# First attention of a four-stage block: scores computed a second time with the keys on the partitions

## The chip, the cores and the metric

The kernel runs on one core of a Trainium2 chip. The core has five engines with queues of their own: PE (TensorE, matrix products and transposes through the array), VectorE (DVE), ScalarE (ACT), GpSimd (POOL) and SyncE (SP), which here only starts DMAs. The metric is the device time of one execution in microseconds, as the median of the runs shown; less is better.

## The reference, cut to what matters

The input `x` is 64 sequences of 64 tokens of 256 features. Four stages follow each other, each on the layer-normalised sum so far: a cross attention (32 heads of 8 features, rotary positions), a feed-forward layer, a second cross attention, and a layer of experts. Only the first is touched:

```python
q = (x @ Wq).reshape(b, n, 32, 8)
k, v = split(ctx @ Wkv, 2)              # 32 heads of 8 each
q, k = apply_axial_rope(q, pos), apply_axial_rope(k, pos)
logits = einsum('bqhd,bkhd->bhqk', q, k) / sqrt(8)
w = softmax(logits)                     # over the 64 keys of a sequence
attn = einsum('bhqk,bkhd->bqhd', w, v)
x = x + attn.reshape(b, n, 256) @ Wout + bout
```

## The kernel before

`attention0` (from L82) works on 32 tiles of 128 tokens; a tile is two sequences. Each engine runs its own program of steps; semaphores tie them together. `steps` (L189) calls `even(t)` and then `odd(t)` on every engine for t from -3 to 34; the middle tiles run in a hardware loop of two tiles per turn. Inside one step an engine works on several tiles at once: PE stacks and scores tile t, transposes the probabilities of t or t-1, weighs the values of t-1 or t-2, projects the output of t-3 and the inputs of t+2. A queue runs strictly in the order written, so a step that waits holds all behind it.

One tile goes this way. Inputs: VectorE scales the row (`normalise`, L489), PE transposes it (L220), ScalarE copies it out (L361), PE makes queries and keys (L229, L230) and the values (L240). Positions: VectorE makes two products (L498, L502), GpSimd adds them (L604). For accuracy a number is carried as an fp16 pair: ScalarE writes the rounded part (`high_heads`, L377), GpSimd the rest (`low_heads`, L610); a head's query takes four groups of eight in `halves` (high, high, low, low), its key (high, low, high, low), so that a product over 32 rows gives all four combinations.

The 32 heads are done in two halves of 16. For a half, PE stacks the heads (`stack_heads`, eight fp16 transposes, L255) into the bank `b_s`, ScalarE copies the queries out (L383) and VectorE the keys (L509), and PE forms the scores into the same bank, now with the query token on the partition (L269: 32 products, each 32 rows by 64 columns). VectorE takes the maximum over the keys (L515) and subtracts it on the way to memory (L518). ScalarE takes the exponential (L387). PE transposes the probabilities in fp32 (L279, eight per half) so that keys lie on the partitions; ScalarE copies them out whole (L392) and rounded (L396), GpSimd writes the rest (L616). PE weighs the values (L288, 24 products of 128 rows with 36 columns per half, a pair of heads in one); a column of ones beside the values gives the denominators. VectorE divides (L534, L540), each in two instructions over 64 partitions. PE transposes the result (L297) and projects it (L306); VectorE adds the residual (L547).

PE's steps stand in this order. Even: stacking (t, first half), inputs of t+2, scores, output transposes of t-3, weighing (t-2, second half), output projection of t-3, transposes of the probabilities (t-1, second half). Odd: stacking (t, second half), values, scores, projections of t+2, weighing (t-1, first half), transposes (t, first half). The stacking of one half waits until the subtraction of the half before has emptied `b_s`.

Of the kernel before, what the change touches and what calls it, by code (L numbers as in the profile page):

```python
# [9 lines left out]
F16 = mybir.dt.float16  # L10
# [6 lines left out]
P = 128  # L17
# [61 lines left out]
OW = 2 * 2 * (HD0 + 1)  # L79


def attention0(nc, io, shared, T):  # L82
# [5 lines left out]
    with ExitStack() as stack:  # L88
# [4 lines left out]
        wv_raw = sb("a_wv_raw", [P, D])  # L93
        wv = sb("a_wv", [P, 2, D // 2])
        wout = sb("a_wout", [P, HALVES, D])
# [7 lines left out]
        lnv = sb("a_lnv", [P, T])  # L103
        ctx_tok = sb("a_ctx", [P, 2, CD])
# [7 lines left out]
        qst = [sb(f"a_q{h}", [P, GL, P], F16) for h in range(HALVES)]  # L112
        kst = [sb(f"a_k{h}", [P, GL, P], F16) for h in range(HALVES)]
        mx = sb("a_mx", [P, HALVES, HH])
        prob = sb("a_prob", [P, HALVES, HH, SEQ])
        probT = sb("a_probT", [P, HALVES, 2, PAIRS, P], F16)
        probT_f = sb("a_probT_f", [P, HALVES, PAIRS * P])
        vbd = sb("a_vbd", [P, 2, 2, HALVES * PAIRS, 2, 2, HD0 + 1], F16)
        id16 = sb("a_id16", [P, P], F16)
        rden = sb("a_rden", [P, HALVES, PAIRS, 2])  # L120
        attn = sb("a_attn", [P, 2, HALVES, PAIRS, 2, HD0])
        attnT = sb("a_attnT", [P, HALVES, P])
# [3 lines left out]
        b_pT = ps("b_pT", (P, 2 * BANK))  # L126

        names = ("w_in", "wv_in", "wo_in", "ident_in", "eps_set", "first_stats", "first_mv", "lnv_done", "pos_in", "wv_set", "zeroed", "ang1", "ang2", "ang3", "trig_done", "table_set",
                 "rstd_done", "xln_done", "xT_done", "xT_used", "v_done", "v_used", "qk_done", "rot_mul",
                 "rot_add", "rot_hi", "rot_split", "st_done", "q_used", "k_used", "s_front", "s_done", "max_done", "sub_done",  # L130
                 "exp_done", "pT_done", "pT_used", "o_done", "rden_done", "o_used", "aT_done", "aT_used",
                 "w_done", "bout_added", "res_done", "stat_done", "mv_done", "v_high", "pT_whole", "pT_high", "id16_set")
# [7 lines left out]
        def rotated(slot, qk):  # L140

            pattern = ("p h (r c) d -> p r h c d", "p h (c r) d -> p r h c d")[qk]
            parts = halves[:, slot, qk, :, :, :].rearrange(pattern, r=2)
            return rot[:, qk * H0:(qk + 1) * H0, :].unsqueeze(2).broadcast_to([P, H0, 2, HD0]), parts[:, 0], parts[:, 1]

        parts_of_heads = [[rotated(slot, qk) for qk in range(2)] for slot in range(2)]
        AHEAD, BEHIND = 3, 3

        @block.sync
        def _(sp):  # L150
# [16 lines left out]
            sp.dma_start(wv_raw[:, :], io["L0_xattn_Wkv"][:, D:2 * D]).then_inc(s["wv_in"], 16)  # L167
# [4 lines left out]
            for p4 in range(2):  # L172
                for p2 in range(2):
                    for p0 in range(2):
                        for hp in range(2):
                            at = 64 * p4 + 32 * p2 + 16 * p0 + 8 * hp
                            row = 64 * p0 + 32 * hp + 16 * p2 + 8 * p4
                            src = io["L0_xattn_Wout"].rearrange("(h r) n -> r h n", h=HALVES)[row:row + HD0]
                            sp.dma_start(wout[at:at + HD0, :, :], src).then_inc(s["wo_in"], 16)
# [32 lines left out]
        def _(pe):  # L212
# [19 lines left out]
            def project_values(t, slot):  # L232
                if is_first(t):
                    have(pe, s["wv_set"], 1)
                have(pe, s["aT_used"], t - 2)
                have(pe, s["res_done"], t - 2)
                cT = xcT[:, slot, KD * P:KD * P + P]
                for b in range(2):
                    for hp in range(2):
                        mm = pe.matmul(b_vo[hp * SEQ:(hp + 1) * SEQ, b * P:(b + 1) * P], cT[:, b * SEQ:(b + 1) * SEQ],  # L240
                                       wv[:, hp, :], start=True, stop=True)
                mm.then_inc(s["v_done"], 1)

            def stack_heads(t, slot, h):
# [5 lines left out]
                have(pe, s["sub_done"], 2 * t + h)  # L250
# [7 lines left out]
            def scores(t, h):  # L258
                n = 2 * t + h + 1
                have(pe, s["q_used"], n)  # L260
                have(pe, s["k_used"], n)
                for j in range(4):
                    if j >= 2:
                        have(pe, s["s_front"], 2 * (n - 1) + j - 1)
                    for g in range(GL):
                        for b in range(2):
                            at = (j % 2) * BANK + (j // 2) * GL * SEQ + g * SEQ
                            seq = slice(b * SEQ, (b + 1) * SEQ)
                            mm = pe.matmul(b_s[seq, at:at + SEQ], qst[h][32 * j:32 * j + 32, g, seq],  # L269
                                           kst[h][32 * j:32 * j + 32, g, seq], start=True, stop=True)  # L270
                    if j < 2:
                        mm.then_inc(s["s_front"], 1)
                mm.then_inc(s["s_done"], 1)

            def transpose_probs(t, h):
# [1781 lines left out]
```

## Time and profile before

| | |
|---|---|
| runs, us | 1823.2, 1824.87, 1828.46 (median 1824.87) |
| profiled execution, us | 1822.66, span 1820.8 |
| PE, VectorE, ScalarE, GpSimd busy, share of the span | 91%, 70%, 59%, 29% |
| mean granted TensorE clock | 0.971 |

The profiled execution is read throughout. Its times are from the span's start. PEld is PE's loading of a stationary operand, which overlaps its products; "x8" behind a row is the number of instructions merged into it. The first attention takes the time up to 436 us, where the next stage sends its first DMA.

### The profile page before, as it was taken

How to read it: one execution, taken by the hardware profiler on the slowest of the kernel's cores; microseconds unless marked ns; L12 is line 12 of the kernel's file. 1: busy time of each engine (PE TensorE's matmuls, PEld its weight loads, DVE VectorE, ACT ScalarE, POOL GpSimd, SP SyncE). 2: the span in 40 equal slices, each digit the busy share in tenths (PEclk: the TensorE clock that was granted, in tenths of full speed). 3: DMA queues.
4: the chain of work that ended last, by engine and by line, in shares of the span. 5: the costliest groups of instructions: out<-in, count | busy, mean ns of one | idle time of the engine just before them, and what ended most of it. 6: DMA issues, size and time to landing. Idle time of an engine off the chain costs nothing. (4 is left out here: it accounts for less than half of the span.)

```text
span 1820.8 us, 43782 instructions
## 1 busy us (share of the span) xinstructions
PE 1660.9 (91%) x15290; PEld 1365.5 (75%) x15290; DVE 1283.0 (70%) x2638; ACT 1065.9 (59%) x2303; POOL 522.3 (29%) x501
## 2 busy tenths in 40 slices
PE   4788888887899999869999999999999999989998
PEld 3666666665688888748888888888888888868665
DVE  5999999995634443467877778787778787766333
ACT  3677777774322322357777777777777777656222
POOL 2666776672300000011111111111111111116566
PEclk9899999997899999989999999999999999999999
DMA  5000000001300000050000000000000000013442
GB/s 170 6 7 6 4 6 6 6 2 51 139 1 0 0 0 0 7 169 16 14 9 14 14 14 14 14 7 14 14 14 14 14 7 15 7 36 136 139 120 81
DMA packets 68030, 59.69 MB, mean 33 GB/s; under 512 B 16762, under 2 KB 63998, under 8 KB 67328
## 3 DMA queue, kind: packets, MB, share of 16 engines
q1 hardware_dynamic: 62688, 46.26, 8.9%
q0 software_dynamic: 5280, 12.61, 2.1%
q8 instruction: 38, 0.62, 0.1%
q14 instruction: 24, 0.20, 0.0%
HBM read 42.03 MB, written 18.65 MB: 33 GB/s over the span
## 5 line engine op out<-in xcount | busy, mean ns | idle before, releaser
L1439 POOL TENSOR_TENSOR c_pn<-c_prob,c_rden 128x256 f32<-128x256 f32 x128 | 78.6, 614 | 644.6 <-DVE c_rden L1385 644.6
L1256 PE MATMUL c_b_out<-c_wm,c_pc 128*128 128x256 f32 x1536 | 215.5, 289 | 0.1
L1364 DVE TENSOR_REDUCE c_ssq<-c_sq 128x4 f32<-128x512 f32 x256 | 169.5, 680 | 52.6 <-ACT c_sq L1295 42.8
L1206 PE MATMUL c_b_q<-c_wq,c_xT 128*128 128x512 f32 x768 | 202.6, 399 | 0.0
L1256 PEld LDWEIGHTS c_b_out<-c_wm,c_pc 128*128 128x128 f32 x1536 | 189.9, 188 | 11.8 <-issue 0.2
L1206 PEld LDWEIGHTS c_b_q<-c_wq,c_xT 128*128 128x128 f32 x768 | 146.0, 190 | 35.6
L1308 ACT ACTIVATE c_qkT<-c_b_t,c_gain 128x512 f32<-128x512 f32 x128 | 88.0, 688 | 107.7 <-PE c_b_t L1217 107.7
L841 ACT ACTIVATE b_sg<-b_gate 128x512 f32<-128x512 f32 x64 | 38.3, 598 | 191.4 <-PE b_gate L779 191.2
L616 POOL TENSOR_TENSOR a_probT<-a_probT_f,a_probT 128x1024 f16<-128x1024 f32 x64 | 136.6, 2135 | 11.7 <-ACT a_probT L396 11.7
L1217 PE MATMUL c_b_t<-ident_sb,c_qk 128*128 128x128 f32 x1024 | 133.8, 273 | 5.7 <-DVE c_qk L1369 5.6
L1382 DVE TENSOR_REDUCE c_den<-c_prob 128x4 f32<-128x256 f32 x128 | 53.8, 420 | 102.1 <-ACT c_prob L1316 102.1
L1200 PE MATMUL c_b_k<-c_wk,c_xT 128*128 128x512 f32 x384 | 122.2, 426 | 2.2 <-POOL c_xT L1434 2.2
L1217 PEld LDWEIGHTS c_b_t<-ident_sb,c_qk 128*128 128x128 f32 x1024 | 114.6, 141 | 7.9 <-DVE c_qk L1369 7.9
L1295 ACT ACTIVATE c_sq<-c_b_q 128x512 f32<-128x512 f32 x128 | 76.4, 597 | 73.4 <-PE c_b_q L1206 73.4
L921 DVE TENSOR_TENSOR b_hid<-b_up,b_sg 128x512 f32<-128x512 f32 x64 | 44.2, 691 | 89.8 <-PE b_up L779 79.1
L1226 PEld LDWEIGHTS c_b_s<-c_qkT 128*64 128x64 f32 x2048 | 70.2, 137 | 47.6 <-issue 46.7
L1300 ACT ACTIVATE c_lns<-c_ssq,eps_col 128x4 f32<-128x4 f32 x256 | 75.4, 295 | 35.6 <-DVE c_ssq L1364 32.0
L392 ACT COPY a_probT_f<-b_pT 128x1024 f32<-128x1024 f32 x64 | 64.5, 1009 | 50.8 <-PE b_pT L279 50.8
L1247 PE MATMUL c_b_pc<-c_probT,c_ctx_k 64*128 64x128 f32 x1024 | 91.6, 298 | 1.4 <-ACT c_probT L1321 1.4
L1390 DVE TENSOR_TENSOR c_pc<-c_b_pc,c_pc 128x512 fp32r<-128x512 f32 x128 | 87.2, 681 | 3.7 <-ACT c_pc L1326 3.7
L1226 PE MATMUL c_b_s<-c_qkT 128*64 128x64 f32 x2048 | 87.8, 228 | 0.6 <-ACT c_qkT L1312 0.6
L1369 DVE TENSOR_TENSOR c_qk<-c_b_k,c_inv 128x512 f32<-128x512 f32 x128 | 87.8, 686 | 0.5
(289 smaller groups left out, 4262.5 us busy)
## 6 DMA issues: line engine op xcount, KB each, us to landing
expert_rows_in<-blank_row SPq DMA_DIRECT2D x39, 128.5 KB, 2.7
d_ring<-expert_rows_in SPq DMA_DIRECT2D x39, 128.5 KB, 2.3
x_sb<-in_x SPq DMA_DIRECT2D x4, 1024.0 KB, 8.8
c_ctx_k<-in_ctx SPq DMA_DIRECT2D x64, 64.0 KB, 2.3
token_base<-x_sb SPq DMA_DIRECT2D x8, 512.0 KB, 3.0
a_ctx<-in_ctx SPq DMA_DIRECT2D x32, 64.0 KB, 1.8
next_weights<-in_L_xattn_Wo SPq DMA_DIRECT2D x1, 2048.0 KB, 8.5
next_weights<-in_L_xattn_Wq SPq DMA_DIRECT2D x1, 2048.0 KB, 12.8
```

Source lines behind the costliest of these rows:

```text
L616: pool.tensor_tensor(probT[:, h, 1, :, :].rearrange("p i n -> p (i n)"), probT_f[:, h, :], probT[:, h, 0, :, :].rearrange("p i n -> p (i n)"),
L1200: mm = pe.matmul(b_k[:, :], xT[a][:, KD * P:KD * P + P], wk[b][:, cols], start=(m == 0), stop=(m == 2))
L1206: mm = pe.matmul(b_q[:, :], xT[a][:, k * P:(k + 1) * P], wq[b][:, k, cols], start=(m == 0), stop=(m == 3 * KD - 1))
L1217: mm = pe.transpose(b_t[i][:, h * P:(h + 1) * P], qk[:, i, h * HD1:(h + 1) * HD1], ident[:, :])
L1226: mm = pe.matmul(b_s[seq, h * SEQ:(h + 1) * SEQ], qkT[:, 0, h, seq], qkT[:, 1, h, seq], start=True, stop=True)
L1247: mm = pe.matmul(out, ctx_k[rows, slot, b, :], probT[rows, :, seq], start=True, stop=True)
L1256: mm = pe.matmul(b_out[:, 0:D], pc[a][:, ch.c % 2, h, :], wm[b][:, ch.c * CH + h, :], start=(ch.c == 0 and h == 0 and m == 0), stop=(ch.c ...
L1308: act.activation(qkT[:, 1, :, :].rearrange("p h n -> p (h n)"), b_t[1][:, :], ACT.Copy, scale=gain[:, 0:1]).then_inc(s["t_used"], 1)
L1364: dve.tensor_reduce(ssq[:, i * CH:(i + 1) * CH], sq[:, i, :].rearrange("p (h d) -> p h d", d=HD1), AX.X, ALU.add).then_inc(s["ssq_done"], 1)
L1369: dve.tensor_tensor(qk[:, i, :].rearrange("p (h d) -> p h d", d=HD1), bank[:, :].rearrange("p (h d) -> p h d", d=HD1), inv[:, i * CH:(i + ...
L1390: dve.tensor_tensor(low, pc_both, high.bitcast(F32), ALU.subtract).then_inc(s["pc_split"], 1)
L1439: pool.tensor_tensor(pn[:, :, :], prob[:, ch.c % 2, :, :], rden[:, :].unsqueeze(2).broadcast_to([P, CH, SEQ]), ALU.mult).then_inc(s["pn_do ...
```

## The change

The maximum is no longer subtracted from the scores. Instead each head's query gets two more rows, the negative maximum as an fp16 pair divided by 32768, and its key the constant 32768 in the same rows, and the scores are formed a second time, with keys and queries swapped, so that the result comes out with the keys on the partitions and the maximum already taken off. The exponential reads this bank.

- PE: the fp32 transposes of the probabilities go. New are `stack_shifted` (four fp16 transposes per half) and `shifted_scores` (32 products per half), interleaved in `both_scores` with the first scores of the next half, which use 24 rows instead of 32. The weighing forms one head per product instead of two: 48 per half, with a stationary operand of 64 columns and 18 columns moving. The values become one product instead of four. Inputs of t+2 move from the even to the odd step, output transposes ahead of the scores, the projections of t+2 behind the weighing.
- ScalarE: `whole_probs` goes; `copy_shifted` is new; the exponential reads the bank `b_r` and writes memory, and the rounded part is made from that; `normalise` is here now, by a scale and a bias. The order is rewritten.
- VectorE: the subtraction goes; behind the maximum, which is written back into `b_s`, come two operations on 16 elements; `normalise` goes, a product for its bias (`centres`) comes once per quarter of the tokens; the reciprocal and the product of `divide` take all 128 partitions at once. At the start, some small memsets are added.
- GpSimd: the eight copies that rearranged the value weights go; the low part of the heads is 8 elements per head instead of 16; the low part of the probabilities comes first in the step.

```diff
-            def scores(t, h):
+            def stack_shifted(t, slot, h):
+                n = 2 * t + h + 1
+                have(pe, s["shift_set"], n)
+                have(pe, s["exp_done"], n - 1)
+                for g in range(GL):
+                    a = HH * h + 4 * g
+                    mm = pe.transpose(b_r[:, g * (P // 2):(g + 1) * (P // 2)].bitcast(F16), halves[:, slot, 0, a:a + 4, :, :], id16[:, :])
+                mm.then_inc(s["again_done"], 1)
...
+                            mm = pe.matmul(b_r[seq, at:at + SEQ], kst[h][32 * j:32 * j + 32, g, seq],
+                                           shq[h][32 * j:32 * j + 32, g, seq], start=True, stop=True)
...
+            def both_scores(t, h, t_r, h_r):
...
+                if real(t):
+                    scores(h, (0, 2)).then_inc(s["s_front"], 1)
+                if real(t_r):
+                    shifted_scores(h_r, (1, 3)).then_inc(s["r_front"], 1)
+                if real(t):
+                    have(pe, s["s_front"], n)
+                    scores(h, (1, 3)).then_inc(s["s_done"], 1)
+                if real(t_r):
+                    have(pe, s["r_front"], m)
+                    shifted_scores(h_r, (0, 2)).then_inc(s["r_done"], 1)
...
-            def transpose_probs(t, h):
...
                 for i in range(PAIRS):
-                    for n, (a, b) in enumerate(((0, 0), (0, 1), (1, 0))):
-                        mm = pe.matmul(b_o[:, i * OW:(i + 1) * OW], probT[:, h, a, i, :], vbd[:, slot, b, h * PAIRS + i, :, :, :],
-                                       start=(n == 0), stop=(n == 2))
+                    for e in range(2):
+                        a = 2 * i + e
+                        f = GL * (a % 4) + a // 4
+                        for n, (x, y) in enumerate(((0, 0), (0, 1), (1, 0))):
+                            mm = pe.matmul(b_o[e * SEQ:(e + 1) * SEQ, i * OW:(i + 1) * OW], probT[:, h, x, f * SEQ:(f + 1) * SEQ],
+                                           vbd[:, slot, y, HH * h + a, :, :], start=(n == 0), stop=(n == 2))
...
             def exponent(t, h):
-                have(act, s["sub_done"], 2 * t + h + 1)
-                act.activation(prob[:, h, :, :], prob[:, h, :, :], ACT.Exp, scale=float(np.float32(1.0) / np.sqrt(np.float32(HD0)))).then_inc(s["exp_done"], 1)
+                have(act, s["r_done"], 2 * t + h + 1)
+                have(act, s["p_split"], 2 * t + h - 1)
+                act.activation(probT_f[:, h, :], b_r[:, :], ACT.Exp, scale=float(np.float32(1.0) / np.sqrt(np.float32(HD0)))).then_inc(s["exp_done"], 1)
...
-            def shift_scores(t, h):
+            def find_maximum(t, slot, h):
...
+                dve.tensor_reduce(b_s[:, 0:HH], b_s[:, :].rearrange("p (f k) -> p f k", k=SEQ), AX.X, ALU.max).then_inc(s["max_done"], 1)
...
+                dve.tensor_scalar(high, top, -1.0 / SHIFT, None, ALU.mult).then_inc(s["shift_high"], 1)
+                have(dve, s["shift_high"], n)
+                dve.scalar_tensor_tensor(out=low, in0=top, scalar=-1.0 / SHIFT, in1=high, op0=ALU.mult, op1=ALU.subtract).then_inc(s["shift_set"], 1)
```

The steps after the change, in each engine's order (first half h0, second h1):

| | even(t) | odd(t) |
|---|---|---|
| PE | stack t h0; output transposes t-3; both scores (t h0, shifted t-1 h1); weigh t-2 h1; output projection t-3 | shifted stack t h0; stack t h1; inputs t+2; values t; both scores (t h1, shifted t h0); weigh t-1 h0; projections t+2; shifted stack t h1 |
| ScalarE | copy shifted t-1 h1; copy queries t h0; normalise t+3; copy output t-3; exp and high_probs t-1 h1 | copy shifted t h0; copy queries t h1; high_heads t+1; copy inputs t+2; values t; exp and high_probs t h0 |
| VectorE | low values t-1; divide t-2 h0; copy keys t h0; rotate t+1; maximum t h0 | residual t-3; copy keys t h1; statistics t-3; divide t-2 h1; maximum t h1 |
| GpSimd | low_probs t-1 h0; add_turned t+1; add_bias t+2 | low_probs t-1 h1; low_heads t+1 |

## Rows read from the trace of the kernel before

**Rows 1.** The page: busy us (share) and instructions of each engine, whole span.

```profile
PE 1660.9 (91%) x15290; PEld 1365.5 (75%) x15290; DVE 1283.0 (70%) x2638; ACT 1065.9 (59%) x2303; POOL 522.3 (29%) x501
```

**Rows 2.** Stretches: us; PE, PEld, DVE, ACT, POOL busy; clock; DMA, GB/s.

```profile
201.39:213.09 11.70, 9.59 (x167) 7.69 (x167) 11.31 (x23) 9.23 (x14) 8.43 (x7) 1.00 0.02 6
222.00:226.00 4.00, 4.00 (x40) 3.36 (x39) 3.32 (x5) 1.65 (x4) 3.25 (x3) 0.59 0.00 0
```

**Rows 3.** Waits from 60 to 380 us: engine, tile, line; total, times, longest.

```profile
PE b_s L255 <- DVE a_prob L518: 25.9, 27, 2.0
```

**Rows 4.** Timeline of SyncE: start, us, queue, line; the next stage's first DMA.

```profile
436.35 0.34 SPq L702 DMA_DIRECT2D b_had<-in_hadamard  x1
```

**Rows 5.** Timeline of VectorE: the residual addition, once per tile.

```profile
88.83 0.41 DVE L547 TENSOR_TENSOR x_sb<-b_vo,x_sb 128x256 f32 x1
...
219.06 0.41 DVE L547 TENSOR_TENSOR x_sb<-b_vo,x_sb 128x256 f32 x1
...
231.90 0.41 DVE L547 TENSOR_TENSOR x_sb<-b_vo,x_sb 128x256 f32 x1
...
374.97 0.41 DVE L547 TENSOR_TENSOR x_sb<-b_vo,x_sb 128x256 f32<-128x256 f32 x1
```

**Rows 6.** Groups by line, 0 to 440 us: shapes xcount | busy us, mean ns | idle before.

```profile
L518 DVE TENSOR_TENSOR a_prob<-b_s,a_mx 128x1024 f32<-128x1024 f32 x64 | 78.4, 1224 | 2.2
L515 DVE TENSOR_REDUCE a_mx<-b_s 128x16 f32<-128x1024 f32 x64 | 78.1, 1220 | 5.5 <-PE b_s L269 4.5
...
L392 ACT COPY a_probT_f<-b_pT 128x1024 f32<-128x1024 f32 x64 | 64.5, 1009 | 50.8 <-PE b_pT L279 50.8
...
L383 ACT COPY a_q<-b_s 128x512 f16<-128x512 f16 x64 | 37.6, 588 | 6.4 <-PE b_s L255 6.3
L540 DVE TENSOR_TENSOR a_attn<-b_o,a_rden 64x128 f32<-64x128 f32 x128 | 36.9, 288 | 4.2
L377 ACT CAST a_halves<-a_rot 128x512 f16<-128x512 f32 x64 | 36.4, 616 | 40.6 <-POOL a_rot L604 40.6
...
L534 DVE RECIPROCAL a_rden<-b_o 64x16 f32<-64x16 f32 x128 | 31.7, 247 | 1.8 <-PE b_o L288 0.9
...
L489 DVE TENSOR_SCALAR a_xln<-x_sb,mv,rstd 128x256 f32 (+1 forms) x32 | 30.0, 942 | 0.7 <-ACT rstd L354 0.7
...
L368 ACT CAST a_vbd<-b_vo 64x256 f16<-64x256 f32 x64 | 26.9, 420 | 0.4
```

**Rows 7.** Line 1769 in a later stage: ns min/median/max, first and last start.

```profile
L1769 ACT ACTIVATE d_sent<-x_sb,d_shift,d_score x32: 585/589/603, 1627.6 to 1682.5; 128x256 f32<-128x256 f32 x32
```

**Rows 8.** Timeline of PE's weight loads over one tile: start, us, line, tile.

```profile
201.39 0.45 PEld L255 LDWEIGHTS b_s<-a_id,a_halves 128*128 128x128 f16 x8 [0.25 <-DVE a_prob L518]
...
202.97 0.68 PEld L269 LDWEIGHTS b_s<-a_k,a_q 32*64 32x64 f16 x32 [0.86 <-ACT a_q L383]
...
204.00 0.67 PEld L288 LDWEIGHTS b_o<-a_vbd,a_probT 128*128 128x128 f16 x24
204.66 0.73 PEld L306 LDWEIGHTS b_vo<-a_wout,a_attnT 128*128 128x128 f32 x4
205.58 0.86 PEld L279 LDWEIGHTS b_pT<-ident_sb,a_prob 128*128 128x128 f32 x8 [0.19 <-ACT a_probT L396]
...
208.21 0.42 PEld L240 LDWEIGHTS b_vo<-a_wv,a_xcT 128*64 128x64 f32 x8
...
210.00 0.73 PEld L229 LDWEIGHTS b_qk<-a_wq,a_xcT 128*128 128x128 f32 x4
...
211.19 0.86 PEld L288 LDWEIGHTS b_o<-a_vbd,a_probT 128*128 128x128 f16 x24
```

**Rows 9.** The same in the second attention: loads of 128x64.

```profile
1004.90 0.55 PEld L1226 LDWEIGHTS c_b_s<-c_qkT 128*64 128x64 f32 x16 [0.36 <-issue]
```

**Rows 10.** Timeline of ScalarE: two instructions that follow each other.

```profile
202.33 0.59 ACT L383 COPY a_q<-b_s 128x512 f16<-128x512 f16 x1
202.81 1.07 ACT L387 ACTIVATE a_prob<-a_prob 128x1024 f32<-128x1024 f32 x1
```

More of the change, by code:

```diff
@@ L170, in _ @@
             sp.dma_start(bout[:, :], io["L0_xattn_bout"].partition_broadcast(P)).then_inc(s["wv_in"], 16)
[L172 to L179, printed above, removed]
+            wout_rows = io["L0_xattn_Wout"].rearrange("(k e d) n -> k d e n", e=2, d=HD0)
+            for k in range(HH):
+                sp.dma_start(wout[HD0 * k:HD0 * (k + 1), :, :], wout_rows[k]).then_inc(s["wo_in"], 16)
             for n, w in enumerate(("L0_ffn_W_up", "L0_ffn_W_gate")):
@@ L265, in scores @@
+            def scores(h, rows):
+                for j in rows:
                     for g in range(GL):
                         for b in range(2):
-                            at = (j % 2) * BANK + (j // 2) * GL * SEQ + g * SEQ
+                            at = (GL * j + g) * SEQ
                             seq = slice(b * SEQ, (b + 1) * SEQ)
-                            mm = pe.matmul(b_s[seq, at:at + SEQ], qst[h][32 * j:32 * j + 32, g, seq],
-                                           kst[h][32 * j:32 * j + 32, g, seq], start=True, stop=True)
@@ new lines, in scores, with shifted_scores @@
+                return mm
+            def shifted_scores(h, rows):
+                for j in rows:
+                    for g in range(GL):
+                        for b in range(2):
+                            at = (GL * j + g) * SEQ
+                            seq = slice(b * SEQ, (b + 1) * SEQ)
+                            mm = pe.matmul(b_r[seq, at:at + SEQ], kst[h][32 * j:32 * j + 32, g, seq],
+                                           shq[h][32 * j:32 * j + 32, g, seq], start=True, stop=True)
+                return mm
@@ L304, in project_output @@
                 have(pe, s["v_used"], t + 3 if before(t, T - 2) else T)
[L305 to L306 removed]
+                for e in range(2):
+                    mm = pe.matmul(b_vo[:, D:2 * D], attnT[:, e, :], wout[:, e, :], start=(e == 0), stop=(e == 1))
                 mm.then_inc(s["w_done"], 1)
@@ L365, in spread_values @@
                 have(act, s["o_done"], 2 * (t - 1))
-                for hp in range(2):
-                    rows = slice(hp * SEQ, (hp + 1) * SEQ)
-                    last = act.copy(vbd[rows, slot, 0, :, :, hp, 0:HD0],
-                                    b_vo[rows, 0:2 * P].rearrange("p (b i d) -> p i b d", b=2, d=HD0))
+                for b in range(2):
+                    rows = slice(b * SEQ, (b + 1) * SEQ)
+                    last = act.copy(vbd[rows, slot, 0, :, b, 0:HD0], b_vo[rows, 0:D].rearrange("p (f d) -> p f d", d=HD0))
                 last.then_inc(s["v_high"], 1)
@@ L374, in high_heads @@
                 have(act, s["rot_add"], t + 1)
-                have(act, s["st_done"], 2 * (t - 1))
-                for whole, high, low in parts_of_heads[slot]:
-                    last = act.copy(high, whole)
+                have(act, s["again_done"], 2 * (t - 1))
+                for whole, high, _, _ in parts_of_heads[slot]:
+                    last = act.copy(high, whole.unsqueeze(2).broadcast_to([P, H0, 2, HD0]))
                 last.then_inc(s["rot_hi"], 1)
@@ L576, in odd @@
                 if real(t):
-                    shift_scores(t, 1)
+                    find_maximum(t, slot, 1)
+                if isinstance(t, int) and 0 < t < PARTS:
+                    centres(t)
                 if isinstance(t, int) and 0 <= t < PARTS - 1:
```

242 lines of the change are left out of this document (114 added, 128 removed).

## The prediction

> **What bounds the kernel now.** I read the page first, then the busy time of each engine in stretches, then the timeline of one tile, last the costs of single lines. The page gives PE 91% and VectorE 70% of the whole span, but these are means over four stages [rows 1]. In one tile of the first attention, the stage that is changed, VectorE is busy 11.31 of 11.70 us, PE 9.59, ScalarE 9.23, GpSimd 8.43 [rows 2]. So VectorE is the bound of this stage, and the waits agree: PE's stacking transposes (L255) stand idle on VectorE's subtraction (L518), 26 us in 27 waits [rows 3]. The stage runs from 0 to 436 us; the next one starts only when its last instruction is done [rows 4]. What the stage saves, the kernel saves.
>
> How long is a tile? The residual addition (L547) runs once per tile. Between 88.83 and 374.97 us lie 24 tiles: 11.92 us each. An undisturbed one takes 11.70 [rows 2], every fourth about 12.84 (219.06 to 231.90) [rows 5]; in the latter the granted clock falls: 222 to 226 us shows 0.59, so most of it at the 1.2 GHz level [rows 2].
>
> **What is removed, added and moved, per tile.** VectorE loses the two subtractions (L518, 2 x 1.22), the input scaling (L489, 0.94) and half of the four reciprocals and four products (L534, L540), as each half now takes one of either instead of two over 64 partitions (2 x 0.247 + 2 x 0.288): 4.45 us. It gains four small operations on 128x16, from PSUM. No row has them; the nearest is the reciprocal over 16 elements from PSUM, 0.247 each, so 1.0; bounds are 0.15 and 0.5 each, 0.6 to 2.0 [rows 6]. 11.31 - 4.45 + 1.0 = 7.9 us: VectorE stops being the bound, even at the upper end.
>
> ScalarE loses two copies of 1024 elements (L392, 2 x 1.01) and gains two copies of the shifted stacks, like L383 (2 x 0.59) [rows 6], and the scaling. The same operation on the same shape with a scale and a bias per partition stands in a later stage at 0.589 [rows 7]. Sum: 9.23 - 2.02 + 1.18 + 0.59 = 9.0 us. GpSimd's low_heads writes 256 instead of 512 elements, the rest stays: below 8.43 us.
>
> PE loses the sixteen fp32 transposes of the probabilities (L279, 2 x 0.86 by its weight-load rows). It gains eight fp16 transposes (half of L255's 0.45 per half of the heads, so 2 x 0.22), a second set of 64 score products (like L269: 32 in 0.68), and its weighing of the values turns from 24 products per half (0.67) into 48 with a stationary operand of 64 columns and 18 moving columns [rows 8]. What one of these 48 costs decides the case, and the trace of before has none. From below: L269's 21 ns, in four row strips. From above: L240's eight 128x64 loads in 0.42, 53 ns, though these are fp32 with 128 columns behind them. Nearest: 16 loads of 128x64 with 64 columns each (L1226), of which the last takes 0.14: (0.55 - 0.14)/15 = 27 ns [rows 8, 9]. I take 27.5 with a little for the change of strips: 48 x 27.5 = 1.32 us per half.
>
> One rule speaks against this. The Trainium skill, TensorE: Matmul & The Clock Gate, section Weight-path perf modes, says that the fast weight load needs 128 weight columns and no fp32 operand, and TensorEngine Tiling (Array Packing), Restrictions, that column tiling switches it off; by the section LDWEIGHTS of the former page a load of 64 columns would take, as an estimate, 64/1.2 = 53 ns. By that rule the sum gains 48 x 26 ns = 1.2 us per half. The 27 ns of L1226 speak against the full price; what the rule would make of the time is the third rival below.
>
> **The sum of a tile, walked along PE.** Time 0 is the start of the shifted stacking at the end of a tile. Its four transposes take 0.22 to issue. With 0.28 for drain and signal (my estimate) ScalarE's copy starts at 0.50, the second one 0.48 after it (as L387 after L383 now [rows 10]); that one ends at 1.57, and PE starts both score sets at 1.62, having waited 0.74 after its stacking and output transposes (0.45 + 0.21). Scores 2 x 0.68 to 2.98; weighing 1.32 to 4.30; output projection 0.92 to 5.22 (L306 to the next L279) [rows 8]. Second half: stacking 0.22 + 0.45, inputs 0.34, values 0.42; the copies hold the scores until 1.62 again; 2.98; 4.30; the projections 1.19 (L229 to L288) end at 5.49 [rows 8]. 5.22 + 5.49 = 10.71 us.
>
> What could be later than PE in this walk? The maximum: first scores done at 2.75, reduction and two small operations from 2.91 to about 4.7; PE asks for it at 5.22: 0.5 to spare. The exponential, which now also holds the next shifted stacking: in the first half 3.2 to 4.3; in the second ScalarE has high_heads, inputs and values (L377 and L368 in pairs [rows 6], less their overlap, and a copy of 0.4: some 2.2 us) until 3.68, exp to 4.75, high_probs to 5.6; PE asks at 5.49, ScalarE's next copy is due at 5.99. Slack 0.7 and 0.35 us. The moved scaling lies in ScalarE's first half, where it would wait 1 us for the shifted scores anyway: it costs nothing, and 0.5 us per tile without that gap. In ScalarE's queue, a copy of the output stands behind it; who waits for that is PE's output projection, due at 4.30.
>
> The loop's turn and semaphore gaps that I don't see: VectorE has 0.4 us of them now (11.31 of 11.70); I add 0.2: 10.9. The dips of the clock cost 0.3 per tile on the mean now. PE will stand still less, but is the bound: I keep 0.2 (bounds 0 and 0.5). So 11.1 instead of 11.92, over the 28 tiles that run steadily: 28 x 0.82 = 23 us.
>
> Beginning and end: GpSimd drops the eight rearranging copies of wv (1.2 us) that hold its first addition, against 1.2 us of added memsets ahead of VectorE's angles and a round trip for the centres: 0 to -1. At the end the chain of the last tile loses transposes and a copy (1.5 + 1.0) and gains a stacking, a copy and a score set (0.4 + 0.6 + 0.8): about -1. The eight VectorE statistics per quarter stay where they were. Together -2 (bounds -5 and +4).
>
> 1822.66 - 25 = 1797.7 us for the profiled execution, which lies 2.2 us below the median of 1824.87: 1800 us as a median.
>
> **The rivals.**
> 1. ScalarE becomes the bound: the 48 products go at L269's 21 ns, PE is 0.31 us shorter per half, and the walk ends where high_probs ends. 10.71 - 0.62 + 0.2 = 10.3 without dips; 28 x 1.62 = 45, with the ends 47: 1777. For: 21 ns is measured on PE; against: with a smaller array tile and other strips between.
> 2. The gain is spent again: at 35 ns, near the middle of the bounds 21 and 53, the two halves take 0.72 more, a tile 11.8 with dips: 1822, no change. The same comes out if VectorE's chain stays the last: its two small operations would need over 0.5 us each beyond my price.
> 3. Slower: each 64-column load costs L240's 53 ns [rows 8]. Then weighing takes 2.54 us per half, a tile 11.1 + 2.44 = 13.5; 28 x 1.6 = +45: about 1868. It decides from 37 ns on, where the tile reaches 11.92.
> 4. Slower by the clock: if every tile, not every fourth, holds a stretch at 1.2 GHz, each costs 1.2 us as in 219 to 232 us [rows 5]: 10.9 + 1.2 = 12.1, +5 us: 1830.
> That the change doesn't do what it says: VectorE's waits would stay as they are; I see no way, since its two longest lines go.
>
> **How the numbers follow.** Forecast (1785 to 1815): 0.56. Rival 1 (1770 to 1785): 0.16. Rival 2: 0.09. Rival 3: 0.09. Rival 4: 0.10. Predicted: 1800. The range leaves out rival 3, and the lower end of rival 1: 1772 to 1838. About 0.3% (5.5 us) can be told from no change: faster 0.73, same 0.09, slower 0.18.
>
> **What the profile after would show.** Right: VectorE below 8.5 us per tile, PE nearly without gaps but for one wait of 0.7 us on ScalarE's copies in each tile, L547 every 10.7 to 11.2 us, weighing 48 loads in about 1.3 us. Wrong: weighing over 1.75 us (rival 3), PE idle on the exponential (rival 1), or PE waiting for the small operations of the maximum; and a stage that ends later than 436 us.

## The result

The changed kernel takes 1773.24 us (median of 4 runs, 1770.68 to 1775.39), the kernel before 1826.62 in the same comparison: ratio 0.9707, 95% interval 0.9687 to 0.9726. Foretold were 1800 us. The direction is right and the time lies just inside the whole range (1772 to 1838), but below the forecast's own interval (1785 to 1815): the gain is 53 us where 25 were worked out, and the nearest case is the first rival (1777).

The stage ends at 385.42 us instead of 436.35 [rows 4]; behind it lie 1386.0 us, before 1384.4. All of the gain is in the changed stage. SyncE's timeline after, with the next stage's first DMA:

```profile
385.42 0.34 SPq L729 DMA_DIRECT2D b_had<-in_hadamard  x1
```

The residual addition once per tile, VectorE's timeline after (as [rows 5]; the line is now L584):

```profile
86.46 0.42 DVE L584 TENSOR_TENSOR x_sb<-b_vo,x_sb 128x256 f32 x1 [0.50 <-POOL x_sb L648]
...
301.59 0.42 DVE L584 TENSOR_TENSOR x_sb<-b_vo,x_sb 128x256 f32 x1 [0.39 <-PE b_vo L333]
311.31 0.42 DVE L584 TENSOR_TENSOR x_sb<-b_vo,x_sb 128x256 f32 x1 [0.51 <-POOL x_sb L648]
320.81 0.42 DVE L584 TENSOR_TENSOR x_sb<-b_vo,x_sb 128x256 f32 x1 [0.40 <-PE b_vo L333]
330.72 0.42 DVE L584 TENSOR_TENSOR x_sb<-b_vo,x_sb 128x256 f32<-128x256 f32 x1 [0.80 <-PE b_vo L333]
```

86.46 to 330.72 are 24 tiles of 10.18 us on the mean (before 11.92). Undisturbed ones take 9.72 and 9.50 in turn (301.59 to 320.81), 9.61 on the mean. Which engine bounds it? Stretches of the changed kernel, columns as in [rows 2]: two undisturbed tiles, then a fall of the clock.

```profile
301.59:311.31 9.72, 8.77 (x269) 6.94 (x267) 8.05 (x20) 9.20 (x16) 7.58 (x7) 1.00 0.02 7
311.31:320.81 9.50, 8.52 (x269) 6.87 (x267) 8.00 (x20) 8.98 (x15) 7.39 (x6) 1.00 0.02 7
202.00:204.00 2.00, 1.77 (x17) 1.00 (x15) 1.56 (x5) 1.97 (x4) 0.44 (x1) 1.00 0.00 0
204.00:206.00 2.00, 1.31 (x89) 1.10 (x91) 2.00 (x5) 1.61 (x4) 1.97 (x2) 1.00 0.00 0
206.00:208.00 2.00, 2.00 (x38) 1.62 (x33) 1.16 (x3) 1.68 (x2) 1.90 (x3) 0.65 0.00 0
208.00:210.00 2.00, 2.00 (x16) 1.80 (x15) 0.70 (x2) 0.86 (x2) 1.91 (x1) 0.50 0.00 0
```

VectorE went to 8.0 us and ScalarE to 9.0 to 9.2, as worked out. But ScalarE is now busy for 95% of the tile, PE for 90%: ScalarE's queue is the bound. Its timeline in the changed kernel shows one gap of 0.3 to 0.4 us per tile, a wait for PE's shifted scores before the exponential (L424) of the second half-tile, and in the two undisturbed tiles beside it none above 0.15 us. The next copy (L419) starts when high_probs (L429) ends, which is the place that rival 1 named:

```profile
304.95 1.02 ACT L424 ACTIVATE a_probT_f<-b_r 128x1024 f32<-128x1024 f32 x1
306.01 1.04 ACT L429 CAST a_probT<-a_probT_f 128x1024 f16<-128x1024 f32 x1
306.96 0.58 ACT L419 COPY a_shq<-b_r 128x512 f16<-128x512 f16 x1
307.44 0.59 ACT L414 COPY a_q<-b_s 128x512 f16<-128x512 f16 x1
307.92 0.61 ACT L388 ACTIVATE a_xln<-x_sb,a_centre,rstd 128x256 f32 x1
308.42 0.37 ACT L434 COPY a_attnT<-b_vo 128x256 f32<-128x256 f32 x1
309.18 1.02 ACT L424 ACTIVATE a_probT_f<-b_r 128x1024 f32<-128x1024 f32 x1 [0.39 <-PE b_r L283]
```

PE's weight loads of one half after, where [rows 8] stood before (the two score sets alternate in short groups, of which the first and the last stand here):

```profile
204.59 0.17 PEld L272 LDWEIGHTS b_s<-a_k,a_q 24*64 24x64 f16 x8 [0.85 <-ACT a_shq L419]
...
205.03 0.23 PEld L272 LDWEIGHTS b_s<-a_k,a_q 24*64 24x64 f16 x16
205.19 0.23 PEld L283 LDWEIGHTS b_r<-a_shq,a_k 32*64 32x64 f16 x16
205.58 0.85 PEld L314 LDWEIGHTS b_o<-a_vbd,a_probT 128*64 128x64 f16 x48 [0.17 <-issue]
```

The 48 weighing loads take 0.85 us: the last one about 0.115, the others (0.85 - 0.115)/47 = 15.6 ns each, not 27.5. Both score sets take 204.59 to 205.58 = 0.99 us here and 0.87 in other halves, not 1.36.

The clock falls more often. In steps of 1 us from 84 to 334 us, the granted clock falls from full 10 times (before 5), each time for 3 to 4 us to 0.50, the 1.2 GHz level; the stretches above show one, behind a wait of PE and its run of small products. Over 86 to 330 us it is 0.94 (before 0.97).

### The profile page after: what moved, and what is told of

It reads as the page before. It is cut to its first block and busy times, and to the rows that moved or that the text cites. A ratio compares the mean times of both kernels' runs of the same rounds, so it can differ in the third digit from the quotient of the medians.

```text
span 1771.4 us, 49900 instructions
## 1 busy us (share of the span) xinstructions
PE 1640.7 (93%) x18426; PEld 1348.5 (76%) x18426; DVE 1180.0 (67%) x2552; ACT 1062.9 (60%) x2335; POOL 492.6 (28%) x493
## 5 line engine op out<-in xcount | busy, mean ns | idle before, releaser
L555 DVE TENSOR_REDUCE b_s<-b_s 128x16 f32<-128x1024 f32 x64 | 78.8, 1231 | 18.9 <-PE b_s L272 18.6
L1396 DVE TENSOR_TENSOR c_qk<-c_b_q,c_inv 128x512 f32<-128x512 f32 x128 | 87.9, 687 | 0.3
```

The lines of the kernel that those rows point to most:

```text
L555: dve.tensor_reduce(b_s[:, 0:HH], b_s[:, :].rearrange("p (f k) -> p f k", k=SEQ), AX.X, ALU.max).then_inc(s["max_done"], 1)
L1396: dve.tensor_tensor(qk[:, i, :].rearrange("p (h d) -> p h d", d=HD1), bank[:, :].rearrange("p (h d) -> p h d", d=HD1), inv[:, i * CH:(i + ...
```

## The experiments

All change the kernel after, where nothing else is said. The mean tile comes from one row of each trace, the loop's register operation ahead of the residual addition; that of the changed kernel, with the first and the last start:

```profile
L584 DVEq FUSED_REGOPS  x24: 57/57/57, 86.4 to 320.7; - x24
```

(320.7 - 86.4)/23 = 10.19 us. In the table, "undisturbed" is half the distance of three residual additions in a row at a granted clock of 1.00 (for the strips: 194.22 to 214.94), the clock is that of 86 to 330 us, and falls are counted as above.

| kernel | us (median) | ratio to before, 95% | tile us | undisturbed | clock | falls |
|---|---|---|---|---|---|---|
| changed | 1773.24 | 0.9687 to 0.9726 | 10.19 | 9.61 | 0.94 | 10 |
| weighing strip by strip | 1788.21 | 0.9782 to 0.9815 | 10.56 | 10.36 | 0.98 | 3 |
| score sets apart | 1776.23 | 0.9716 to 0.9749 | 10.26 | 10.04 | 0.98 | 3 |
| both | 1881.54 | 1.0304 to 1.0375 | 13.54 | none | 0.81 | 25 |
| ScalarE's copies doubled | 1781.28 | 0.9741 to 0.9792 | 10.37 | 9.96 | 0.94 | 5 |
| scaling on VectorE | 1804.85 | 0.9865 to 0.9925 | 11.39 | none | 0.90 | 15 |
| wait filled | 1756.04 | 0.9614 to 0.9646 | 9.61 | 9.61 | 1.00 | 0 |
| wait filled, inputs copied by VectorE | 1747.72 | 0.9569 to 0.9601 | 9.37 | 9.37 | 0.99 | 2 |

**The two prices.** Theory: the small products are cheap because neighbours lie in different strips of the array. The first run weighs one column strip after the other, the second issues one score set after the other, so that PE waits for the first row strips of each set by itself (the guards `if real(...)` are left out).

```
-                for i in range(PAIRS):
-                    for e in range(2):
+                for e in range(2):
+                    for i in range(PAIRS):
```
```
                 scores(h, (0, 2)).then_inc(s["s_front"], 1)
-                shifted_scores(h_r, (1, 3)).then_inc(s["r_front"], 1)
                 have(pe, s["s_front"], n)
                 scores(h, (1, 3)).then_inc(s["s_done"], 1)
+                shifted_scores(h_r, (1, 3)).then_inc(s["r_front"], 1)
```

> The changed kernel, with the 48 weighing products of a half in another order: first the 24 of one column strip of the array, then the 24 of the other (in the changed kernel the strip alternates every three). Theory A (a product costs 17.7 ns because two strips work side by side): without the alternation the 48 take 1.2 us or more instead of 0.85, PE's walk of a tile grows by 0.7 us, past ScalarE's 9.6, and the kernel gets 8 to 15 us slower than the changed one, about 1783 to 1788. Theory B (17.7 ns is what any such product costs, whatever the strip): the 48 still take 0.85 us, and the time stays at 1773 within 3 us.

> The changed kernel, with the two score sets one after the other instead of interleaved. Theory A (the two sets take 0.99 us instead of the predicted 1.36 because they work in different row strips at the same time and cover each other's waits): each set takes 0.68 to 0.8 us, both 1.4 to 1.6, the second set ends 0.4 to 0.6 us later in each half, and the exponential with it; ScalarE's wait in the even half grows, a tile by 0.3 to 0.6 us: 8 to 17 us slower than the changed kernel. Theory B (interleaving gives nothing, 15 ns is what a product of this size costs with two banks to write to): both sets stay at 1.0 us, no change within 3 us.

PE's weight loads in the kernel that weighs strip by strip:

```profile
149.99 1.49 PEld L314 LDWEIGHTS b_o<-a_vbd,a_probT 128*64 128x64 f16 x48
```

and in the one with the sets apart:

```profile
200.74 0.23 PEld L272 LDWEIGHTS b_s<-a_k,a_q 24*64 24x64 f16 x16 [0.35 <-ACT a_q L412]
201.18 0.23 PEld L272 LDWEIGHTS b_s<-a_k,a_q 24*64 24x64 f16 x15 [0.21 <-PE b_s L272]
...
201.78 0.23 PEld L283 LDWEIGHTS b_r<-a_shq,a_k 32*64 32x64 f16 x16 [0.24 <-PE b_r L283]
202.05 0.84 PEld L312 LDWEIGHTS b_o<-a_vbd,a_probT 128*64 128x64 f16 x48
```

In one strip the same 48 loads take 1.49 us, (1.49 - 0.115)/47 = 29 ns each: the order alone makes 15.6 of it. The Trainium skill, TensorEngine Tiling (Array Packing), section Key Properties, says that different tiles of the array load and multiply in parallel; the two orders agree with it. In a score set, 16 loads take 0.23 us; the 1.31 us from 200.74 to 202.05 hold two waits of 0.21 and 0.24 on PE's own front row strips, which the interleaved order covers with the other set. So the 0.68 that I took from L269 [rows 8] for one set held such a wait too: 0.23 + 0.21 + 0.23 = 0.67.

With the strips undone the time is Theory A's (1788.21). With the sets apart the traced sets are Theory A's, but the time is nearly Theory B's (3.0 us more): the undisturbed tile grows by 0.43, and 3 falls of the clock instead of 10 give most of it back. The 0.43 lies on ScalarE, whose wait for the shifted scores grows from 0.39 and 0.31 us per tile to 0.83 and 0.75:

```profile
207.53 1.02 ACT L422 ACTIVATE a_probT_f<-b_r 128x1024 f32<-128x1024 f32 x1 [0.83 <-PE b_r L283]
...
217.59 1.02 ACT L422 ACTIVATE a_probT_f<-b_r 128x1024 f32<-128x1024 f32 x1 [0.75 <-PE b_r L283]
```

**Is ScalarE the bound?** A second copy of the output and of the inputs on ScalarE, into spare tiles, adds 0.37 and 0.49 us per tile.

```
+                act.copy(spare[:, 0, :], b_vo[:, 0:2 * P])
                 act.copy(attnT[:, :, :], b_vo[...])
...
+                act.copy(spare_in[:, 0, :], b_xT[:, 0:KD * P + P])
                 act.copy(xcT[:, slot, :], b_xT[:, 0:KD * P + P])
```

> The changed kernel, with two copies of ScalarE done twice, the first time into a tile that nobody reads: the output copy (0.37 us, even step) and the input copy (0.49 us, odd step). Theory A (ScalarE is the bound): a tile grows by what the two occupy, some 0.65 us, the kernel by 15 to 20 us. Theory B (PE is the bound and ScalarE has room): both lie in waits, no change within 4 us.

+8.0 us lies between the two theories. An undisturbed tile grows by 0.35 us (180.59 to 200.50 are two: 9.96), and 5 falls instead of 10 give about half of it back. ScalarE's timeline there:

```profile
192.75 0.49 ACT L395 COPY a_spare_in<-b_xT 128x384 f32<-128x384 f32 x1
193.12 0.50 ACT L396 COPY a_xcT<-b_xT 128x384 f32<-128x384 f32 x1
...
198.08 0.39 ACT L438 COPY a_attnT<-b_vo 128x256 f32<-128x256 f32 x1
198.51 1.02 ACT L427 ACTIVATE a_probT_f<-b_r 128x1024 f32<-128x1024 f32 x1
```

The second copy of the inputs holds ScalarE's queue for 0.37 us (192.75 to 193.12), in the odd step, which has no wait to spare. The second copy of the output costs nothing: it fills the wait before the exponential, which is gone here. So ScalarE alone bounds the odd step; in the even step it is its copies, PE's scores behind them and its exponential behind those. The last line of the table gives the opposite edit.

**The scaling left on VectorE.**

```
-                act.activation(xln[:, slot, :], x_sb[:, t, :], ACT.Identity, bias=centre[...], scale=rstd[...])
+                dve.tensor_scalar(xln[:, slot, :], x_sb[:, t, :], mv[:, t, 0:1], rstd[...], ALU.subtract, ALU.mult)
```

> The changed kernel, with the input scaling back on VectorE (the part of the change that moved it undone). Theory A (ScalarE, 94.6% busy in an undisturbed tile of 9.6 us, is now the bound): ScalarE loses 0.5 us per tile, VectorE, at 8.0, has room for 0.94; the kernel gets 6 to 12 us faster than the changed one, about 1762 to 1767. Theory B (PE is the bound, as predicted): the time stays within 3 us, or grows where VectorE's longer queue delays the maximum.

31.6 us lost, though VectorE has 1.6 us to spare per tile. VectorE's and GpSimd's timelines of this kernel (start, us):

```profile
19.44 0.40 DVE L518 TENSOR_SCALAR a_xln<-x_sb,mv,rstd 128x256 f32<-128x256 f32 x1
...
153.20 2.01 DVE L518 TENSOR_SCALAR a_xln<-x_sb,mv,rstd 128x256 f32 x1
...
163.71 2.12 DVE L518 TENSOR_SCALAR a_xln<-x_sb,mv,rstd 128x256 f32 x1
...
152.93 2.13 POOL L633 TENSOR_TENSOR a_probT<-a_probT_f,a_probT 128x1024 f16<-128x1024 f32 x1
...
163.54 2.12 POOL L633 TENSOR_TENSOR a_probT<-a_probT_f,a_probT 128x1024 f16<-128x1024 f32 x1
```

Alone, ahead of the loop, the scaling takes 0.40 us. In these two tiles of the loop it takes 2.01 and 2.12 and ends 0.15 and 0.17 us after GpSimd's subtraction ends. The second keys stand behind it on VectorE, and PE's scores behind those. Three runs bear on why: a form with two tensors as inputs (in this kernel and in the one before), and the same scaling at another place. The next two diffs are against the line and the place in this kernel, and cut.

```
-    tensor_scalar(..., mv[:, t, 0:1], rstd[:, bass.ds(t, 1)], ...)
+    scalar_tensor_tensor(..., scalar=mv[:, t, 0:1], in1=rstd[:, bass.ds(t, 1)].broadcast_to([P, D]), ...)
```

> The changed kernel with the input scaling on VectorE as in the run before, but as an operation on two tensors (the reciprocal deviation read as a broadcast second operand) instead of one tensor and two scalars. Theory A (the one-tensor form, 1.83 us on the mean and up to 2.13, is held up by GpSimd's subtraction that runs at the same time; the two-tensor form is not): it takes about 0.42 us, as the residual addition of the same size does, ScalarE keeps the 0.6 us that it gains, and the kernel is 6 to 14 us faster than the changed one, 1760 to 1767. Theory B (VectorE's queue has no room for any scaling in the odd step): it stays over 1790.

> The kernel before, with nothing changed but the input scaling in the two-tensor form on VectorE. Theory A: it takes 0.42 us instead of 0.94, and as VectorE is the bound there, a tile loses 0.4 to 0.5 us and the kernel 11 to 16: 1808 to 1813. Theory B (the 0.94 us is the price of this shape in either form): no change within 4 us.

1808.04 us (0.9891 to 0.9928, tile 11.68, clock 0.88), and in the kernel before 1828.03 us (1.0016 to 1.0035): the form is no cure. It takes 0.48 us alone and 2.15 in the median tile of the changed kernel, and ends 0.28 us after the subtraction. Now the place (with the filled wait described below):

```
                 add_residual(t - 3)
-                normalise(t + 3, 1 - slot)
                 copy_keys(t, 1)
...
                 divide(t - 2, slot, 1)
+                normalise(t + 3, 1 - slot)
                 find_maximum(t, slot, 1)
```

> The scaling on VectorE as before (with 8 transposes in the even step's wait), but issued behind the divisions and ahead of the second maximum, where GpSimd in the trace waits for ScalarE's probabilities, instead of behind the residual addition, where it met GpSimd's subtraction of 2.13 us in each tile. Theory A: it is that overlap that holds the scaling; here it takes 0.40 to 0.7 us, the mean tile is 9.3 to 10.0, the time 1748 to 1768. Theory B: the scaling is slow wherever it stands in a tile (1.5 us or more): tile 10.5 or more, 1788 or more.

1758.25 us (0.9616 to 0.9651), tile 9.63, clock 0.99. VectorE's and GpSimd's timelines there:

```profile
201.76 0.55 DVE L521 TENSOR_SCALAR a_xln<-x_sb,mv,rstd 128x256 f32 x1
...
211.25 0.68 DVE L521 TENSOR_SCALAR a_xln<-x_sb,mv,rstd 128x256 f32 x1
...
200.02 2.13 POOL L636 TENSOR_TENSOR a_probT<-a_probT_f,a_probT 128x1024 f16<-128x1024 f32 x1
...
209.65 2.13 POOL L636 TENSOR_TENSOR a_probT<-a_probT_f,a_probT 128x1024 f16<-128x1024 f32 x1
```

Again it ends 0.16 and 0.15 us after the subtraction, but here it meets only that one's last part. So the overlap holds it, and on VectorE at this place it costs no more than on ScalarE (1756.04). Nor does it gain, though ScalarE is rid of it: it stood in ScalarE's even step, whose wait for PE's scores is now 0.80 and 0.90 us instead of 0.3 to 0.4. The Trainium skill, GPSIMD Engine Reference, section Specifications, says that the two engines share their ways into SBUF, with contention where VectorE's instruction works in a two-port mode or has two inputs in SBUF; both forms here were held. The trace of before had it too: L489 at 942 ns [rows 6], of which I made a price instead of asking what held it. It ends there 0.15 us after the subtraction:

```profile
207.77 1.04 DVE L489 TENSOR_SCALAR a_xln<-x_sb,mv,rstd 128x256 f32 x1
...
206.53 2.13 POOL L616 TENSOR_TENSOR a_probT<-a_probT_f,a_probT 128x1024 f16<-128x1024 f32 x1
```

**The clock.** Eight fp16 transposes of the identity, into columns that nothing reads, in the wait of PE's even step (added work, 0.54 us):

```
                 transpose_output(t - 3, 1 - slot)
+                for g in range(8):
+                    pe.transpose(b_xT[:, KD * P + P:KD * P + P + P // 2].bitcast(F16), id16[:, :], id16[:, :])
                 both_scores(t, 0, t - 1, 1)
```

> The changed kernel with eight more fp16 transposes per tile (0.45 us), of the identity into unused columns of a bank, in PE's wait of the even step. Theory A (the granted clock falls where PE has stood still, twelve times between 84 and 334 us): the filled wait makes the falls fewer, the mean clock rises from 0.94 to 0.97 or more, and the kernel gets 4 to 12 us faster. Theory B (the falls don't hang on this wait): the clock stays at 0.94 and the time within 3 us, or grows by up to 8 us where the wait was shorter than 0.45.

The same stretch in the changed kernel:

```profile
86.00:330.00 244.00, 221.12 (x6361) 177.09 (x6360) 192.53 (x456) 218.96 (x361) 179.47 (x145) 0.94 0.02 7
```

and with the wait filled:

```profile
86.00:330.00 244.00, 230.41 (x6869) 187.80 (x6868) 203.62 (x485) 230.39 (x380) 188.73 (x152) 1.00 0.02 7
```

No fall is left and the tile is 9.61 us, the undisturbed one: the falls cost the changed kernel 17.2 us by the medians, 14 by the two ratios to before (0.9707 and 0.9630), more than the 4 to 12 of Theory A. (The expectation speaks of twelve falls; counted in steps of 1 us they are 10.) The kernel before gains only a little from two such fills per tile, as it had 5 falls and is VectorE's:

> The kernel before with eight such transposes in each of two waits of PE per tile (ahead of the even step's scores and of the odd step's stacking). Theory A (the clock's falls cost the kernel before 0.3 us per tile, 11.92 on the mean against 11.62 undisturbed): 6 to 10 us faster than before, 1814 to 1818, clock 0.99 or more. Theory B (with VectorE as the bound a slower PE costs nothing): no change within 3 us.

1818.09 us (0.9951 to 0.9985), 4 falls, tile 11.83. For the scaling on VectorE:

> The input scaling back on VectorE (1805 when tried alone), plus the filled wait. Theory A (most of the 32 us came from the clock, 0.90, and not from VectorE's queue): the undisturbed tile there is 10.07, 0.4 above the filled kernel's 9.70, so 1762 to 1772. Theory B (VectorE, held 1.8 us per scaling by GpSimd, is the bound by itself): 1785 or more.

1820.0 us, but from 1795.68 to 1828.77 over ten runs (0.9893 to 0.9976), 11 falls. All ten are beyond Theory A's 1772; whether the transposes helped or hurt this kernel they don't tell. With 24 or 12 transposes more ahead of the input transposes, whose step has the wait of 2 us:

```
                 have(pe, s["xT_used"], t)
+                fill(24)
                 for k in range(KD):
```

> The changed kernel with the scaling back on VectorE (as in the run with the scaling on VectorE, 1804.85 us, mean tile 11.41, clock 0.90 from 86 to 330) and with idle stretches of TensorE filled in both steps of a tile: 8 transposes ahead of both scores in the even step, and 24 ahead of the input transposes in the odd step, whose wait for VectorE's second keys was 1.9 to 2.0 us. Theory A: what that kernel lost beyond its undisturbed tile of 10.1 us was the clock's falls behind that wait; with the wait filled the granted clock is 0.97 or more, the mean tile 10.1 to 10.5, the time 1766 to 1782. Theory B: the loss is VectorE's scaling held by GpSimd itself, in most tiles; the clock rises but the mean tile stays above 11.0, the time 1795 to 1812.

> As the scaling on VectorE with both waits filled (1800.8 us, clock 0.99, mean tile 10.98, TensorE 95% busy), with 12 transposes instead of 24 ahead of the input transposes in the odd step. Theory A: in that kernel the 24 transposes (1.34 us) were longer than the wait they filled, and TensorE became the bound; with 12 the clock stays at 0.97 or more, the mean tile is 10.2 to 10.7 and the time 1772 to 1792. Theory B: VectorE's held scaling sets the tile at full clock too: mean tile 10.8 or more, 1793 to 1805.

1800.8 us (0.9851 to 0.9889; tile 10.98, 1 fall) and 1797.91 (0.9837 to 0.9870; tile 11.22, 6 falls). That is Theory B in time. With 24, with 12 and with none of them ahead of the input transposes, undisturbed tiles take 11.1 and 10.5 us in turn, 10.8 on the mean, so the 24 lengthen none; the 10.07 us that the expectation above took for an undisturbed tile were tiles with a clock of 0.90 to 0.95, in which the hold happened to be short (1.02 us from 175.76, 1.29 from 199.02). At full clock the scaling at its old place thus costs 1.2 us per tile over 9.61. At that price the hold is the larger part of the 1.8 us that lie between 11.39 and 9.61, the clock the rest.

**Both prices at once.**

> The changed kernel with both things undone that came out cheaper on PE than priced: the 48 weighing products strip by strip (1.49 us per half when tried alone) and the two score sets one after the other (1.31 instead of 0.99 us). Theory A (these two prices are the whole miss; the walk along PE is otherwise right): the undisturbed tile is 10.71 + 2 x (1.49 - 1.32) - 2 x (1.36 - 1.31) = 10.95 us, and the kernel comes to 1796 to 1806, the time predicted. Theory B (the gain came from somewhere else as well, such as the ends or the clock): under 1793.

> Both score sets apart and weighing strip by strip, as in the run that came to 1881, plus the eight transposes in PE's wait that kept the clock at its upper level in the run of 1756. Theory A (the two prices and the clock are independent causes; the walk along PE holds where the clock does): the tile is 10.95 us, 1.25 more than the 9.70 of the filled kernel, and over 27 tiles that is 34 us: 1782 to 1798, and the mean clock between 86 and 330 us is 0.97 or more. Theory B (longer PE work itself brings the clock down, whatever the wait): still over 1830 with a clock under 0.9.

> The changed kernel with both product orders undone (weighing one column strip after the other, the two score sets apart; 1881.5 us, mean tile 13.66, clock 0.81 from 86 to 330), and 8 whole transposes ahead of the 48 weighing products in each step, 0.46 to 0.5 us each time at full clock. TensorE is never idle there, so they are added work. Theory A: the loss is the clock, which falls in the run of small products; with full transposes among them it stays up (0.97 or more), and the tile is what the prices alone give, 10.36 (one strip) + 0.45 (sets apart) + 2 x 0.46 = 11.7 us, the time 1881 - 28 x 1.95 = 1826, between 1812 and 1842. Theory B: the transposes only add to a TensorE that is the bound: 13.66 + 0.92 / 0.81 = 14.8 us per tile, the time 1890 to 1920, and the clock stays near 0.81.

> The changed kernel with 8 transposes in the even step's wait (as in the filled one, 1756.04 us, tile 9.61, clock 1.00), and the weighing one column strip after the other (without the transposes: 1788.21 us, tile 10.56, clock 0.98). Theory A: the clock stays at 0.97 or more and TensorE is the bound; the tile is 10.36 to 10.7 as part of the transposes (0.46) lies in the wait: 1780 to 1797. Theory B: one expensive order is enough to bring the clock down as in the kernel with both (0.81): tile over 11.3, over 1805.

> The changed kernel with 8 transposes in the even step's wait, and the two score sets one after the other (without the transposes: 1776.23 us, tile 10.26, clock 0.98). Theory A: the clock stays at 0.97 or more, the tile is 9.9 to 10.4: 1764 to 1780. Theory B: the clock falls as in the kernel with both orders undone: tile over 10.8, over 1790.

These runs combine the diffs above; the one with transposes ahead of each weighing adds

```
                 have(pe, s["o_used"], 2 * t + h)
+                for g in range(8):
+                    pe.transpose(b_o[:, 0:P // 2].bitcast(F16), id16[:, :], id16[:, :])
```

Here my theory fell three times. Both orders undone give 1881.54 us, slower than before and outside both theories; filled in the even wait 1863.55 (1.0188 to 1.0232; tile 13.64, clock 0.81, 27 falls), Theory B; with 8 transposes ahead of each weighing and the even wait unfilled 1951.69 (1.0614 to 1.0769; tile 16.23, clock 0.75), beyond what either theory gave. One order alone with the even wait filled: strips 1787.10 (0.9781 to 0.9814; tile 10.51, clock 0.99), sets 1774.54 (0.9712 to 0.9744; tile 10.20, clock 0.99). Both are Theory A's. Their undisturbed tiles, as without the transposes, are 10.36 and 10.04: the orders cost 0.75 and 0.43 us over 9.61, together 10.8. The kernel with both has 13.54, and 13.54 x 0.81 = 11.0, as an estimate of its tile at full clock. One tile with both, in the run with the even wait filled, did run at full clock and took 11.11; so of the 2.7 us that lie between 10.8 and 13.54 the clock makes all but 0.2 to 0.3. The stretch of the kernel with both, and that tile:

```profile
86.00:330.00 244.00, 225.37 (x4761) 185.93 (x4762) 143.35 (x342) 167.37 (x269) 134.42 (x108) 0.81 0.02 5
...
414.39:425.50 11.11, 10.61 (x277) 9.06 (x275) 7.89 (x19) 8.70 (x15) 7.51 (x6) 1.00 0.01 3
```

PE is busy for 92% of the first. So PE is no idler there than in the changed kernel, and the clock falls more. Filling the even wait changed neither the clock nor the mean tile (13.64); what it gained, 18 us by the medians and 7 at the stage's end of the two profiled executions (488.31 and 481.23), lies ahead of and behind the loop. Why the clock falls there stays open.

**A better one.** With the wait filled, the copy of the inputs goes from ScalarE to VectorE, ahead of the second maximum.

```
-                act.copy(xcT[:, slot, :], b_xT[:, 0:KD * P + P])
+                dve.tensor_copy(xcT[:, slot, :], b_xT[:, 0:KD * P + P])
```

> The changed kernel with the filled wait, and with the copy of the transposed inputs (128x384 out of a PSUM bank) moved from ScalarE's odd step to VectorE's, ahead of the second maximum. Theory A (ScalarE, 94.7% busy, is the bound of the filled kernel, above all in the odd step): it loses 0.4 us, VectorE has 1.6 us of room per tile, and a tile gets 0.2 to 0.4 us shorter: 1745 to 1751. Theory B (PE is as close to the bound, or VectorE's maximum comes later by the copy): 1754 to 1762.

1747.72 us, 25.5 less than the changed kernel: 17.2 by the clock, 8.3 by ScalarE's relief. An undisturbed tile is 0.24 us shorter (9.37), of the 0.38 that the copy took in ScalarE's odd step. That agrees with ScalarE as the bound of this step.

## Why the prediction was half right

- **The stage's saving is the kernel's.** Right: 50.9 us at the stage's end, where the two profiled spans differ by 49.4.
- **VectorE stops being the bound, at 7.9 us.** Right: 8.0. The small operations of the maximum take 0.228 and 0.229 us (priced 0.25).
- **ScalarE at 9.0 us, scaling at 0.589.** Right: 8.98 to 9.20, and 0.61.
- **PE becomes the bound at 10.71 us.** Wrong, and this is the step that failed: its two prices. Weighing, priced 1.32 us per half, takes 0.85; the score sets, priced 1.36, take 0.87 to 0.99. The walk itself holds where PE stays the bound. In the kernel that weighs strip by strip it gives 10.71 + 2 x 0.17 - 2 x 0.37 = 10.31, measured 10.36 undisturbed; with both orders undone 10.71 + 2 x 0.17 - 2 x 0.05 = 10.95, measured 11.11 in the one tile at full clock. With the true prices it gives 10.71 - 2 x 0.47 - 2 x 0.37 = 9.03, below the 9.6 of ScalarE's 9.0 to 9.2 with its gap: rival 1. (0.87 for the sets in one of the two halves makes the first and the last of these 0.12 less.) With the sets apart alone it gives 9.67, measured 10.04: there too ScalarE is the bound, with its longer wait. The row nearest in shape, L1226 [rows 9], was a poor witness: its loads are fp32 and their products have 64 moving columns, against fp16 and 18. By its code it changes the column strip with each product too, so the order isn't what sets it apart; which of the other two does, no run shows.
- **The clock costs 0.2 us per tile.** Wrong by a factor of three: 10.19 - 9.61 = 0.58. I took PE's higher share as a reason for fewer falls; there were 10 instead of 5. The two errors work against each other: 28 x (10.9 - 9.61) = 36 us more gain by the prices, 28 x (0.58 - 0.2) = 11 less by the falls; with the 25 foretold that makes 50 of the 53 measured.
- **Rival 1 names the mechanism, but its 1777 us are near by luck.** Its tile of 10.3 us has no falls in it; the undisturbed tile, bound by ScalarE, is 9.61, and the falls add 0.58.
- **Rival 3, no gain from narrow loads.** Its 53 ns per load appear in no order: 15.6 alternating, 29 in one strip. The Trainium skill, TensorEngine Tiling (Array Packing), section Restrictions, has column tiling switch the fast load off; no run here comes near the estimate that was worked out by it.
- **Rival 4, the clock in every tile.** Not here, but in the kernel with both orders: at nearly the prices that I assumed, the tile at full clock is 11.0 to 11.1 us (forecast 10.9 without falls), and the time is 1881 us. A sum at full clock was not enough.
- **Moving the scaling costs nothing.** Right: with the wait filled, taking it off ScalarE again gained nothing (1758.25 against 1756.04). But its worth was not priced: left at its old place on VectorE it would have cost 31.6 us, as VectorE's spare time doesn't help an instruction that is held until GpSimd is done.

## What to carry to other kernels

Price small TensorE products by the order in which they visit the strips of the array, and read from a row whether its time holds a wait. Before an operation is priced by its mean, compare it with the shortest one of the same shape in the trace: 0.40 against 0.94 us says that something holds it, and what runs beside it at its end says what. When the bound moves to TensorE or near it, look at the granted clock over the whole stage: some idle transposes in its one regular wait were worth 1%, but in the kernel with both orders undone they left the clock at 0.81, and ahead of its weighing they cost 70 us.

## What was unexpected of the hardware

- 48 loads of 128x64 fp16 with products of 18 columns: 15.6 ns each when two column strips alternate every three loads, 29 ns in one strip.
- A VectorE scaling of 128x256 fp32 that takes 0.40 us alone is held until 0.15 us after a GpSimd subtraction of 128x1024 beside it ends (up to 2.12 us); with two tensor inputs until 0.28 us after it.
- The granted clock fell 10 times in 250 us with PE 91% busy, not once with 94% after eight transposes per tile were added, and 25 times with 92% in the kernel with both orders undone.
